# Projections on a second bank, an earlier output projection and a reordered opening in an eight-core attention and feed-forward layer

## What was changed

Seven units (four of queries, three of the output projection) accumulate in TR, the bank of the turns, and the waits on that bank are worked out from a list of all its uses. The units are placed anew: queries and keys of head groups 0 and 1 come ahead of their values, one value unit leaves the opening, and the four output units are evacuated in slots 20, 30, 36 and 38 of pass 1 instead of 30, 39, 42 and 45. The second norm's moments, rows and turns follow at slots 42, 45 and 51 instead of 49, 51 and 53, and the up projection begins at slot 56 instead of 58. The rounding of the high part of turned tiles ("x", "f") and of the first feed-forward pieces goes from DVE to ACT. The statistics of the second element go from pass 0 to pass -1. In the opening the loads are reordered and held back by waits on the conditioning weights, the second conditioning half is computed ahead of the second half of the first transposes, and the split of the first key weights comes before the modulation.

```diff
-        W_PIECES = [("k", 0), ("q", 0), ("v", 0), ("k", 1), ("q", 1), ("v", 1), ("o", 0), ("o", 1)]
+        W_PIECES = [("k", 0), ("q", 0), ("k", 1), ("q", 1), ("v", 0), ("v", 1), ("o", 0), ("o", 1)]
         W_FIRST = 2
-        W_SPLIT_AT = {36: ("v", 0), 41: ("k", 1), 45: ("q", 1), 46: ("v", 1), 51: ("o", 0), 54: ("o", 1)}
+        W_SPLIT_AT = {36: ("k", 1), 41: ("q", 1), 45: ("v", 0), 48: ("v", 1), 51: ("o", 0), 54: ("o", 1)}
...
             return [SUB * t + s for s in range(SUB)]
-        UNITS = [(-1, "k", 0, 0, whole_slot(9), 40), (-1, "q", 0, 0, whole_slot(10), 44), (-1, "v", 0, 0, [44, 44, 45, 45], 46),
-                 (-1, "k", 0, 1, [46] * SUB, 47), (-1, "q", 0, 1, [48, 48, 50, 51], 52), (-1, "v", 0, 1, [52, 53, 54, 55], 56),
-                 (-1, "v", 0, 2, [57, 58, 59, 60], 61),
-                 (0, "k", 0, 2, [0, 0, 1, 2], 3), (0, "q", 0, 2, [5, 5, 6, 7], 8), (0, "v", 0, 3, [11, 11, 12, 13], 14),
-                 (0, "k", 0, 3, [17, 18, 19, 20], 22), (0, "q", 0, 3, [24, 24, 25, 25], 26),
-                 (0, "k", 1, 0, [36, 36, 37, 37], 39), (0, "q", 1, 0, [41, 41, 42, 42], 43), (0, "v", 1, 0, [45, 46, 47, 47], 49),
-                 (0, "k", 1, 1, [51, 52, 53, 54], 55), (0, "q", 1, 1, [57, 57, 58, 58], 59),
-                 (1, "v", 1, 1, [0, 1, 2, 2], 3), (1, "k", 1, 2, [5, 5, 6, 6], 7), (1, "q", 1, 2, [9, 9, 10, 10], 11),
-                 (1, "v", 1, 2, [13, 14, 14, 15], 16), (1, "k", 1, 3, [18, 18, 19, 20], 22), (1, "q", 1, 3, [24, 24, 25, 25], 26),
-                 (1, "o", 0, 0, [29, 29, 30], 30), (1, "v", 1, 3, [32, 33, 34, 35], 36), (1, "o", 0, 1, [38, 38, 39], 39),
-                 (1, "o", 0, 2, [41, 41, 42], 42), (1, "o", 0, 3, [44, 44, 45], 45)]
-        OPENING_UNITS = 7
+        UNITS = [(-1, "k", 0, 0, whole_slot(9), 40), (-1, "q", 0, 0, whole_slot(10), 44), (-1, "k", 0, 1, [44, 44, 45, 45], 46),
+                 (-1, "q", 0, 1, [46] * SUB, 47), (-1, "v", 0, 0, [50, 50, 51, 53], 55), (-1, "v", 0, 1, [57, 57, 58, 59], 60),
+                 (0, "k", 0, 2, [0, 1, 1, 2], 3), (0, "q", 0, 2, [3, 3, 4, 5], 6), (0, "v", 0, 2, [5, 6, 7, 8], 9),
+                 (0, "v", 0, 3, [12, 13, 14, 15], 16), (0, "k", 0, 3, [18, 19, 20, 21], 22), (0, "q", 0, 3, [24, 24, 25, 26], 27),
+                 (0, "k", 1, 0, [36, 36, 37, 38], 39), (0, "q", 1, 0, [41, 41, 42, 42], 43), (0, "v", 1, 0, [43, 44, 45, 46], 47),
+                 (0, "k", 1, 1, [49, 50, 51, 52], 55), (0, "q", 1, 1, [57, 57, 58, 59], 59), (0, "v", 1, 1, [60, 61, 62, 62], 63),
+                 (1, "k", 1, 2, [2, 3, 4, 5], 7), (1, "q", 1, 2, [9, 9, 10, 10], 11), (1, "v", 1, 2, [11, 12, 13, 14], 15),
+                 (1, "o", 0, 0, [18, 19, 20], 20), (1, "k", 1, 3, [21, 21, 22, 22], 23), (1, "q", 1, 3, [25, 26, 26, 27], 27),
+                 (1, "o", 0, 1, [28, 29, 30], 30), (1, "v", 1, 3, [31, 32, 33, 34], 35), (1, "o", 0, 2, [34, 35, 36], 36),
+                 (1, "o", 0, 3, [37, 37, 38], 38)]
+        ON_TURNS = {("q", 0, 2), ("q", 1, 0), ("q", 1, 1), ("q", 1, 2), ("o", 0, 0), ("o", 0, 1), ("o", 0, 2)}
+        OPENING_UNITS = 6
         TURNS = sorted([(SUB * t + (t % 4 == 0), "neg", (t + 2) // NH, (t + 2) % NH // 2)
                         for t in range(0, NH, 2)]
                        + [(19, "x", 1, 0), (21, "x", 1, 1), (27, "x", 1, 2), (30, "x", 1, 3)]
-                       + [(53, "f", -1, 0), (54, "f", -1, 1), (56, "f", -1, 2), (57, "f", -1, 3)])
+                       + [(51, "f", -1, 0), (52, "f", -1, 1), (53, "f", -1, 2), (54, "f", -1, 3)])
...
+        ATTN_AT = {31: 0, 46: 1, 62: 2, 78: 3, 103: 4, 110: 5, 126: 6}
         LAST = 2 * NG - 1
...
         STACK_AT = {-1: {45: [(1, 0)], 47: [(1, 1)], 48: [(1, 2)], 49: [(1, 3)],
-                         54: [(1, 4)], 58: [(1, 5)], 60: [(1, 6)], 62: [(1, 7)]},
-                    0: {10: [(0, 8)], 11: [(0, 9)], 19: [(0, 10)], 20: [(0, 11)], 28: [(0, 12)], 29: [(0, 13)],
+                         50: [(1, 4)], 59: [(1, 5)], 60: [(1, 6)], 62: [(1, 7)]},
+                    0: {9: [(0, 8)], 10: [(0, 9)], 19: [(0, 10)], 20: [(0, 11)], 29: [(0, 12)], 30: [(0, 13)],
                         35: [(0, 14)], 36: [(0, 15)], 45: [(1, 0)], 46: [(1, 1)], 51: [(1, 2)], 52: [(1, 3)],
                         61: [(1, 4)], 62: [(1, 5)]},
                     1: {3: [(0, 6)], 4: [(0, 7)], 13: [(0, 8)], 14: [(0, 9)], 19: [(0, 10)], 20: [(0, 11)],
-                        28: [(0, 12)], 29: [(0, 13)], 35: [(0, 14)], 36: [(0, 15)]}}
+                        29: [(0, 12)], 30: [(0, 13)], 35: [(0, 14)], 36: [(0, 15)]}}
         WARM_UP = 18
-        KEEP_WARM = (4, 8, 5, 11)
+        KEEP_WARM = (4, 6, 2, 14)
...
         FW_LOAD_AT = {40: 0, 41: 1, 42: 2, 43: 3, 50: 4, 51: 5, 53: 6, 57: 7, 61: 8, 62: 9}
         FW_SPLIT_AT = {52: 0, 57: 2, 58: 1, 60: 3, 62: 4}
         FIRST_ORDER = [0, 2, 1, 3, 4, 5]
-        UP_AT = {58: (0, [0]), 58.5: (0, [1]), 59: (0, [2]), 59.5: (0, [3]),
-                 61: (1, [0]), 61.5: (1, [1]), 62: (1, [2]), 63: (1, [3])}
+        UP_AT = {56: (0, [0]), 57: (0, [1]), 58: (0, [2]), 59: (0, [3]),
+                 60: (1, [0]), 61: (1, [1]), 62: (1, [2]), 63: (1, [3])}
...
-        MOMENTS_AT, ROWS_AT = 12, {13: 0, 14: 1, 15: 2, 16: 3}
+        MOMENTS_AT, ROWS_AT = 5, {6: 0, 7: 1, 13: 2, 14: 3}
         RESID_AT = {7: 0, 13: 1, 17: 2, 21: 3}
-        MOMENTS2_AT, ROWS2_AT = 49, [51, 51, 52, 52]
+        MOMENTS2_AT, ROWS2_AT = 42, [45, 45, 46, 46]
...
+            _, kind, bb, n, _, _ = UNITS[i]
+            if (kind, bb, n) in ON_TURNS:
+                return TR
             return SUM if i < OPENING_UNITS and i % 2 else G
...
             return 4 * b + n
+        def unit_freed(i):
+
+            _, kind, bb, n, _, _ = UNITS[i]
+            return {"k": qk_lo, "q": qk_lo, "v": v_copied, "o": res_done}[kind], unit_index(kind, bb, n) + 1
+
+        def turn_freed(kind, bb, n):
+
+            return {"neg": neg_copied, "x": xt_copied, "f": ft_copied}[kind], (8 if kind == "neg" else KD) * bb + n + 1
+
+
+        TURN_USES = sorted([(64 * b + when, kind, b + rel, n) for b in range(-1, NB) for when, kind, rel, n in TURNS
+                            if 0 <= b + rel < NB and not (kind == "f" and f_bank(n) is not TR) and not (kind == "x" and b == -1)]
+                           + [(64 * u[0] + u[4][-1], "unit", i, 0) for i, u in enumerate(UNITS) if (u[1], u[2], u[3]) in ON_TURNS])
+
+        def turn_bank_freed(time):
+
+            used = [use for use in TURN_USES if use[0] < time]
+            if not used:
+                return qk_lo, 0
+            _, kind, i, n = used[-1]
+            return unit_freed(i) if kind == "unit" else turn_freed(kind, i, n)
+
         def bank_freed(i):
-            back = 2 if i < OPENING_UNITS else 1
-            if i < back:
-                return qk_lo, 0
-            _, kind, bb, n, _, _ = UNITS[i - back]
-            return {"k": qk_lo, "q": qk_lo, "v": v_copied, "o": res_done}[kind], unit_index(kind, bb, n) + 1
-
-        def turn_bank_freed(b, i):
-
-            freed = {"neg": neg_copied, "x": xt_copied, "f": ft_copied}
-            j, back = i - 1, 0
-            while True:
-                if j < 0:
-                    j, back = j + len(TURNS), back + 1
-                _, kind, rel, n = TURNS[j]
-                if b - back < -1:
-                    return freed[kind], 0
-                if not 0 <= b - back + rel < NB or kind == "f" and f_bank(n) is not TR:
-                    j -= 1
-                    continue
-                return freed[kind], (8 if kind == "neg" else KD) * (b - back + rel) + n + 1
+            if unit_bank(i) is TR:
+                return turn_bank_freed(64 * UNITS[i][0] + UNITS[i][4][0])
+            same = [j for j in range(i) if unit_bank(j) is unit_bank(i)]
+            return unit_freed(same[-1]) if same else (qk_lo, 0)
         def passes(one_pass):
...
                     condition(0, 1, k)
+                stay_warm(KEEP_WARM[1], ps[7])
+                for k in range(KD):
+                    condition(0, 0, k)
+                turn_condition(0, 1)
                 pe.wait_ge(z_done, TT)
                 for f in range(KD):
                     for q in range(2, TT):
                         last = pe.transpose(ps[f][:, q * P:(q + 1) * P], xz[:, q, f * P:(f + 1) * P], ident[:])
                     last.then_inc(x_turned, 1)
-                turn_condition(0, 1)
-                stay_warm(KEEP_WARM[1], ps[7])
-                for k in range(KD):
-                    condition(0, 0, k)
                 stay_warm(KEEP_WARM[2], ps[7])
                 turn_condition(0, 0)
...
                                    scale=mod[:, 1, 0, f, b:b + 1]).then_inc(ft_copied, 1)
+                    if b == 0 and f == 0:
+                        wait(act, qk_ready, 2 * KD * NB)
+                        wait(act, v_ready, 4 * NB)
+                    if b and f == 0:
+                        wait(act, o_ready, TT * NB)
+                    wait(act, ft_copied, KD * b + f + 1)
```

(98 more changed lines are left out.)

## The program it belongs to

```python
def _layernorm(x, w, b):
    mu = jnp.mean(x, axis=-1, keepdims=True)
    var = jnp.var(x, axis=-1, keepdims=True)
    return (x - mu) * jax.lax.rsqrt(var + EPS) * w + b
...
xn = _modulate(_layernorm(x, ln1_w, ln1_b), shift_a, scale_a)   # t_emb @ wt_attn + bt_attn, split
q, k, v = heads(xn @ wq + bq), heads(xn @ wk + bk), heads(xn @ wv + bv)
attn = jax.nn.softmax(jnp.einsum('bhqd,bhkd->bhqk', q, k) / math.sqrt(hd), axis=-1)
out = jnp.einsum('bhqk,bhkd->bhqd', attn, v).transpose(0, 2, 1, 3).reshape(B, S, D)
x = x + (out @ wo + bo)
xn = _modulate(_layernorm(x, ln2_w, ln2_b), shift_f, scale_f)   # t_emb @ wt_ffn + bt_ffn, split
h = jax.nn.gelu(xn @ w1 + b1, approximate=False)
x = x + (h @ w2 + b2)
```

## Baseline

| | |
|---|---|
| measured, median of 3 (lowest to highest) | 485.58 us (485.2 to 487.47) |
| the profiled execution's own time | 482.09 us |
| its span on the slowest core, core 4 | 480.6 us |
| spans of the eight cores | 474.1 to 480.6 us |
| busy PE, PEld | 433.7 us (90%), 302.1 us (63%) |
| busy DVE, ACT, POOL | 274.4 us (57%), 175.6 us (37%), 132.6 us (28%) |
| chain that ended last | PE 76%, DVE 9%, issue 8%, ACT 3%, DMA 2%, POOL 1% |

### Profiler output for the unedited kernel

How to read it: one execution, slowest core, us unless ns; L and a number is a source line. 1 busy time by engine, 2 the same in 40 slices (tenths; PEclk the granted TensorE clock), 3 DMA queues, 4 the chain that set the end, 5 groups by cost and what they waited for, 6 DMA issues and landing times.

```text
span 480.6 us, 6995 instructions; the slowest of 8 cores (474.1 to 480.6 us)
## 1 busy us (share of the span) xinstructions
PE 433.7 (90%) x2108; PEld 302.1 (63%) x2108; DVE 274.4 (57%) x370; ACT 175.6 (37%) x248; POOL 132.6 (28%) x82
## 2 busy tenths in 40 slices
PE   6989889985989798989993979999999999999997
PEld 6767645543555464635540445688888888888885
DVE  5264565677375737455486577954545665653433
ACT  0364244543354434453333516322213533333310
POOL 4045127334224334631325306140040001210000
PEclk9999999998899989998998759999999999999999
DMA  7986623223022351402413031262122354332002
GB/s 190 299 302 145 132 99 88 67 57 78 0 67 66 72 148 24 110 2 66 111 45 92 19 88 45 78 230 65 46 87 69 90 181 145 89 109 67 0 0 87
DMA packets 23347, 45.11 MB, mean 94 GB/s; under 512 B 3472, under 2 KB 3600, under 8 KB 23312
## 3 DMA queue, kind: packets, MB, share of 16 engines
q1 hardware_dynamic: 23312, 44.68, 32.7%
HBM read 29.92 MB, written 2.10 MB: 67 GB/s over the span
## 4 chain that ended last, share of the span: by engine, by line
PE 76%; DVE 9%; issue 8%; ACT 3%; DMA 2%; POOL 1%; SPq 0%; DVEq 0%; ACTq 0%; POOLq 0%
PE ps L509 17%; PE ps L441 9%; PE st_pair L630 8%; PE s_pair L630 8%; PE s_pair L548 6%; PE ps L477 5%; PE st_pair L534 5%; PE ps L394 5%; PE ps L451 5%; PE ps L492 2%; DVE recip L901 2%; DVE neg_max L929 1%; DMA xz<-x_part 1%; ACT probs L770 1%; PE ps L516 1%
## 5 line engine op out<-in xcount | busy, mean ns | idle before, releaser
L929 DVE TENSOR_REDUCE neg_max<-s_pair 128x2 f32<-128x1024 f32 x60 | 73.2, 1220 | 74.4 <-PE s_pair L548 65.4
L770 ACT ACTIVATE probs<-st_pair 128x1024 f32<-128x1024 f32 x64 | 65.4, 1022 | 91.9 <-PE st_pair L534 89.6
L1097 POOL TENSOR_TENSOR x_sums<-probs 128x1024 f32<-128x1024 f32 x16 | 38.7, 2420 | 122.7 <-ACT probs L770 112.5
L509 PE MATMUL ps<-xnT,w_ring 128*128 128x512 f32 x192 | 50.5, 411 | 5.0 <-DVE xnT L865 4.2
L548 PE MATMUL s_pair<-stack 96*128 96x512 f32 x120 | 42.7, 437 | 12.8 <-DVE neg_max L929 10.1
L548 PEld LDWEIGHTS s_pair<-stack 96*128 96x128 f32 x120 | 18.8, 190 | 51.1 <-issue 49.9
L534 PE MATMUL st_pair<-stack 97*128 97x512 f32 x128 | 44.7, 432 | 5.5 <-ACT probs L770 4.9
L630 PE MATMUL st_pair<-w_ring,hid 128*128 128x512 f32 x192 | 49.0, 390 | 0.5 <-DVE hid L1031 0.5
L630 PE MATMUL s_pair<-w_ring,hid 128*128 128x512 f32 x192 | 48.8, 389 | 0.0
L1029 DVE CAST hid<-hid_full 128x512 fp32r<-128x512 f32 x32 | 14.9, 465 | 58.6 <-PE s_pair L630 56.8
L1097 POOL TENSOR_TENSOR y_sums<-probs 128x1024 f32<-128x1024 f32 x16 | 38.5, 2406 | 32.9 <-ACT probs L770 16.7
(11 more groups left out here) (140 smaller groups left out, 570.2 us busy)
## 6 DMA issues: line engine op xcount, KB each, us to landing
stack<-staging SPq DMA_DIRECT2D x84, 128.0 KB, 2.4
raw<-w SPq DMA_DIRECT2D x32, 256.0 KB, 2.7
raw_high<-w SPq DMA_DIRECT2D x32, 256.0 KB, 2.8
wt_raw_attn<-wt_attn SPq DMA_DIRECT2D x4, 512.0 KB, 11.0
xz<-x_part SPq DMA_DIRECT2D x2, 1024.0 KB, 11.3
wt_raw_ffn<-wt_ffn SPq DMA_DIRECT2D x4, 512.0 KB, 10.1
stack<-staging_second SPq DMA_DIRECT2D x12, 128.0 KB, 2.3
xz<-x_part SPq DMA_DIRECT2D x2, 512.0 KB, 6.1
```

Of the source, the lines that this page charges most:

```text
L509: last = pe.matmul(HB[i % 2][:], r(w1_ring[:, i % FRING, a, k, :]), r(fnT[b][:, d, k, :]), start=(k == 0 and j == 0), stop=(k == KD - 1 an ...
L770: act.activation(probs[:, mine, :], st_pair[:], ACT.Exp, scale=SCALE).then_inc(full_done, 1)
L929: dve.tensor_reduce(neg_max[:, h // 2 % 2, h % 2, s:s + 2], s_banks(bb, (SUB * h + s) // 2)[1][:], AX.X, ALU.max, negate=True).then_inc(ma ...
L1097: pool.tensor_tensor(y_sums[:] if y else x_sums[:, part], probs[:, 2 * (first % PRING):2 * (first % PRING) + 2, :], probs[:, 2 * (second % ...
```

## On the chip

New time over old: 0.9563, so faster.

The changed kernel took 467.93 us (median of 4 runs, 463.09 to 472.32) beside 485.39 us of the kernel before (median of 4, 483.38 to 487.47). The ratio is 0.9563 with a 95% interval of 0.9484 to 0.9642, so the change takes 4.4% off, some 21 us of 485. In the two slowest of the four runs, the profiled one among them, a single core came in late (470.8 and 469.0 us), so the ratio rests on the other two, 463.09 and 465.29 us.

What follows compares the result with a forecast made beforehand. TensorE, busy 433.7 of 480.6 us, was taken to bound the kernel, with its idle and half-clock time to win. 6 + 2 + 3 + 1 - 1.5 = 10.5 us gave 475 us, range 466 to 484 us.

Steps and rivals of the forecast that it cites:

- The hole between second norm and up projection: Pass 1, second norm handing over to up projection: TensorE waits 6.4 us for normalised rows, 4.2 us for low parts.
- 6 us of idle time: Pass 1, second norm to up projection: 6 us gained of TensorE's 10.5 us idle in three 5 us windows.
- 2 us of clock: Pass 1, behind the first idle gap: 2 us gained of 2.5 us lost while TensorE works at clock 0.50.
- 1.5 us for emptied slots: Pass 1, slots 39 to 56 without projections: small waits on exponentials and maxima give back 1.5 us.
- wait for the normalised rows: Pass 1, ahead of the turns: TensorE's 6.4 us wait should go, with rows normalised six slots ahead at slot 45.
- 3 us from the relief of VectorE: Pass 0 and like places: casts on ScalarE and statistics moved ahead make VectorE late less often, 3 us gained.
- The single wait of 4.46 us: Pass 0: TensorE idle 4.46 us until a maximum was there, after VectorE's 2.65 us low-part subtraction behind a stretched cast.
- The opening: Opening, TensorE idle 1.65 of 5 us while VectorE splits first tiles: weight split ahead of modulation gains about 1 us.
- The strongest way to a slower kernel: Late first pass loses 3 us in the opening, shifted gap 4 us in pass 1: 492 us; slower has chance 0.08.

## Looking back

### Why the direction was right and the size too small

Stages are named here by ScalarE's 64 exponentials, counted from 0: exponential 0 opens pass 0, 32 opens pass 1, and 52 is slot 40 of pass 1. Stage lengths, and idle times and clocks where no core is named, are medians of the eight cores in the profiled runs.

**The main cause.** The gain is 4.4% (ratio 0.9563), some 21 us, and most of it comes from the new schedule of pass 1 together with a second bank: the output projection's units stand up to ten slots earlier among the key, query and value units, the second norm and its turns follow earlier, and seven units accumulate in a second bank so that they can stand that close. With the pass-1 slots of before and the output units in their old bank, the rest as changed, the kernel took 475.7 us (0.9809): 12 of the 21 us are lost. Neither the slots nor the bank does it alone. With the new slots but one bank the kernel took 483.6 us (ratio 0.9975); with the second bank but all the old slots 481.9 us (0.9952). With one bank TensorE stood 16.8 us before first matmuls of units for evacuations of ScalarE and VectorE, waits that the changed kernel doesn't have. The Trainium skill (Perfetto Trace Analysis, Matmuls) advises to rotate independent matmul groups through different PSUM banks so that an evacuation overlaps the next group; the 16.8 us agree with it for dense slots, while with the old slots the second bank was worth 0.5%.

**The hole between second norm and up projection: right, a little small.** The prediction took 6 us of idle time and 2 us of clock, less 1.5 us for emptied slots, 6.5 us. Measured from exponential 52 to the fourth gelu are 9.1 us, 15.1 us less 6.0 us of work moved out. The wait for the normalised rows fell from 6.4 to 1.1 us, TensorE's idle time in this stage from 13.4 to 6.9 us, and the granted clock rose from 0.80 to 0.91, all on core 4. With the norm, turns and up projection alone at their old slots the wait was 5.9 us and the ratio 0.969, a loss of 6 us.

**The stretch before the hole: the step that was missing.** The sum had no term for what the early output units do between the start of pass 1 and slot 40; it only counted on the wait behind them. In the kernel before TensorE was idle 7.1 of 73.3 us there on core 4, at a clock of 0.95 and 0.96 (0.98 on the median core), in waits of at most 2.2 us each; in the changed kernel it is idle 0.95 of 66.4 us at full clock. The stretch fell from 71.8 to 66.1 us with 3.1 us more work in it, which is 8.8 us; counted from the kernel before with the second bank alone it is 5.1 us, so the missing term is 5 to 9 us. With the old pass-1 slots this stretch took 69.1 us with 6.0 us less work in it, a loss of 9.0 us. With only the norm, its turns and the up projection late it kept its 66.3 us, so the gain in it hangs on the units and not on the norm. Whether on the output units' slots, their bank or the slots of the key and value units beside them was not taken apart.

**Pass 0 and the casts: the saving was put down to the wrong cause.** The prediction took 3 us from the relief of VectorE. TensorE's waits for row maxima did shrink in pass 0, from 8.8 to 8.9 us on every core to 5.7 us on four cores and 3.3 to 3.5 us on the other four, and its idle time fell from 14.3 to 10.8 us. But the granted clock there fell from 0.98 to 0.95, TensorE was busy 7.6 us longer with 5.7 us of work moved in, and 0.9 us was left (4.8 us counted from the kernel before with the second bank alone). With all these casts back on VectorE the waits for maxima were 7.1 us and the idle time 11.4 us, and the kernel took 464.3 us (ratio 0.958), the same as the changed one. The step that failed is that fewer operations on VectorE would by themselves shorten the time. The single wait of 4.46 us that the prediction named is 4.26 us on the same core: two operations took 2.22 and 2.82 us beside GpSimd's additions, where a 2.65 us subtraction and a stretched cast had stood before.

**The opening: wrong.** The prediction took 1 us. The first exponential starts at 54.4 us before and after, although a value unit of 2.9 us left the opening; four further kernels with the new opening have 53.0 to 53.5 us. With the old order of loads, conditioning and splits it starts at 52.8 us and the kernel takes 464.3 us, the changed kernel's time. The reordering, the earlier split of the weights in it, gains nothing while the chain runs through the conditioning weights' load: 13.3 us of it on core 4.

**The sum.** Against the forecast of 10.5 us, the four stages up to the fourth gelu gained 15.9 us: 2.6 us more than forecast in the hole and 8.8 us in the stretch that had no term, less 2.1 us in pass 0 and 3.9 us in the opening. The forecast was exceeded because the missing term outweighs the two that were put too high.

**The strongest way to a slower kernel** was a late first pass and a hole only shifted. The first pass starts at 54.4 us as before, and with the emptied slots TensorE is idle 6.9 us in the stage in which it was idle 13.4 us, on core 4.

**What stays open.** The second bank in the old kernel gives 481.9 us, and the changed kernel with the old pass-1 slots gives 475.7 us. Between these two lie the new slots of pass 0, a value unit moved there from pass 1, the output units' bank, the casts and the opening. The traces of the two are level at exponential 52 (233.9 and 235.2 us), and 3.6 us apart at the fourth gelu (298.8 and 295.2 us). In between, where both have the same slots, TensorE waits 4.9 us for the low parts of the turned tiles with the casts on VectorE and 1.8 us for a turned tile with the casts on ScalarE, on core 5. So the casts probably do pay, by some 3 us, where the turns are late, and nothing where they are early; no run undoes them with late turns, so this is read from the traces and not shown. The ratio gives 21 us, the fourth gelu of the median core in the profiled runs 16.0 us; part of the rest lies in the slowest cores of the runs, whose time in the kernel before varied from 481.8 to 488.5 us, and no run here takes it apart.

### What to carry to other kernels

Before pricing an earlier placement by the wait that it removes at its end, also look at what the moved work fills on the way: in the stretch that receives it, waits of at most 2.2 us each and the clock behind them were worth 5 to 9 us here, beside the big hole's 9.1 us. When work units are packed densely, count the accumulator banks first. A unit in the same bank can start only when the one before it is evacuated (with one bank eleven units waited for that here, 0.4 to 2.3 us each), and a second bank is worth much with dense slots (some 19 us) and little with loose ones (2.3 us).

### What the runs showed of the hardware that was not expected

The same operation of VectorE took up to four times as long beside an addition of GpSimd as without one. In the changed kernel, core 4, timeline of VectorE and GpSimd from 244 us (two operations of 128x512 each on the lines with x2):

```profile
244.23 1.00 DVE L1004 TENSOR_SCALAR staging<-xz,neg_mean,rstd 128x512 f32<-128x512 f32 x2
...
246.28 3.05 DVE L1004 TENSOR_SCALAR staging<-xz,neg_mean,rstd 128x512 f32<-128x512 f32 x2
249.25 2.85 DVE L943 SCALAR_TENSOR_TENSOR attnT<-heads_raw,vec,attnT 128x512 fp32r<-128x512 f32 x1
```

```profile
246.44 2.60 POOL L1118 TENSOR_TENSOR x_sums<-probs 128x1024 f32<-128x1024 f32 x1 [4.00 <-ACT probs L793]
249.01 2.54 POOL L1118 TENSOR_TENSOR y_sums<-probs 128x1024 f32<-128x1024 f32 x1
```

The same pair of operations took 1.00 us with GpSimd idle and 3.05 us beside an addition of 2.60 us, and its end coincides with the addition's end within 0.3 us. The operation of L943 took 2.85 us beside the next addition and 0.74 us in the kernel before, where it ran after the additions (115.27 us, core 4). The Trainium skill (SBUF — State Buffer, Who interferes with whom) says that VectorE and GpSimd share one pair of ports as an exclusive lock for a whole instruction. These rows agree with it.

How much TensorE loses by it can differ from core to core with the same program. In pass 0 of the changed kernel, where two such operations of VectorE meet two additions, both were stretched on core 4 (2.22 and 2.82 us) and TensorE waited 4.26 us. On core 1 the first of them started 0.02 us after the addition by the trace and took 0.68 us, while the addition took 2.94 us instead of 2.38 us, and TensorE waited 1.89 us. In two of the experiments' kernels, the one with only the second norm, its turns and the up projection late and the one with all pass-1 slots of before, pass 0 took 108.7 to 108.9 us on the five cores with the short wait and 111.1 to 118.6 us on the eleven with the long one. No run changes this wait alone, so that it is the cause of the difference is not shown; but the kernel's time is that of its slowest core, and it is worth a look before the next change.
